# Mixed rows of images 8 to 63 by way of DRAM, in a spectral-convolution tower

## The diff under test

A DRAM tensor `mixed_rows` holds 48 rows of 640 floats for each image: 20 real, 20 imaginary and 8 of zeros. In passes 0 to 15 of each layer SyncE stores a sixteenth of `mixed` there: 16 images, one of the two parts, 10 of the 20 rows, 400 KB; group g of 16 images is complete after pass 4g + 3. Images 8 to 63 then load `tt` as 48 rows of the DRAM tensor; images 0 to 7 load as before. The zero rows are written once, in pass 1 of the first layer. The mix weights of the next layer are loaded in passes 13 to 62; they were loaded in passes 4 to 53.

```diff
+        NEAR, BEHIND = 8, 13
...
                 def load_tt(i, part, rows, n):
+                    if i >= NEAR:
+                        sp.wait_ge(st_m[i // 16], 64 * (layer + 1))
+                        sp.wait_ge(st_pads, 16)
+                        sp.dma_start(tt[i % 2][rows:rows + 48, 0:n],
+                                     m_dram[i, :, part.start * 128:part.stop * 128]).then_inc(ld_tt[i % 2], 16)
+                        return
                     sp.dma_start(tt[i % 2][rows:rows + 2 * MODES, 0:n],
                                  mixed[i:i + GI + 1:GI, :, part, :].rearrange("r k a c -> r k (a c)")).then_inc(ld_tt[i % 2], 16)
...
+                def store_rows(i):
+                    g, r, kw = i // 4, i // 2 % 2, i % 2 * (MODES // 2)
+                    sp.dma_start(m_dram[g * 16:(g + 1) * 16, r * MODES + kw:r * MODES + kw + MODES // 2, :],
+                                 mixed[r * GI + g * 16:r * GI + (g + 1) * 16, kw:kw + MODES // 2, :, :].rearrange("i k a c -> i k (a c)")
+                                 ).then_inc(st_m[g], 16)
...
-                    if layer < LAST and 4 <= i < 4 + MIXS // 2:
-                        load_mix(i - 4)
+                    if layer == FIRST and i == 1:
+                        sp.wait_ge(pads, 1)
+                        sp.dma_start(m_dram[:, 2 * MODES:48, :], lift_sb[0:GI, :].unsqueeze(1).to_broadcast([GI, 8, KHH * 128])).then_inc(st_pads, 16)
+                    if i < 16:
+                        store_rows(i)
+                    if layer < LAST and BEHIND <= i < BEHIND + MIXS // 2:
+                        load_mix(i - BEHIND)
...
+            gp.wait_ge(pe_lift, QUADS)
+            gp.memset(lift_sb[0:GI, :], 0.0).then_inc(pads, 1)
```

More of the change, by code:

```diff
@@ L82, in token_tower @@
 def token_tower(nc, x_rows, x_cols, dft, mix_w, conv_w, conv_b, first_w, fc0_w, fc0_spec, fc1_w, fc1_b, fc2_w, fc2_b,
-                x_dram, h_dram):
+                x_dram, m_dram, h_dram):
     f32 = mybir.dt.float32
@@ L160, in token_tower @@
         st_x = [sem(f"st_x{u}") for u in range(2)]
-        st_h = sem("st_h")
+        st_h, pads, st_pads = sem("st_h"), sem("pads"), sem("st_pads")
+        st_m = [sem(f"st_m{g}") for g in range(4)]
         zeroed, pe_turn, pe_comb, act_comb, dve_cb = sem("zeroed"), sem("pe_turn"), sem("pe_comb"), sem("act_comb"), sem("dve_cb")
@@ L1321 @@
     x_dram = nc.dram_tensor("x_pixels", (IMAGES, 128, 1024), _mybir.dt.float32, kind="Internal").ap()
-    token_tower(nc, *args[:13], x_dram, h_dram)
+    m_dram = nc.dram_tensor("mixed_rows", (IMAGES, 48, KHH * 128), _mybir.dt.float32, kind="Internal").ap()
+    token_tower(nc, *args[:13], x_dram, m_dram, h_dram)
     attention_and_experts(nc, h_dram, *args[13:], out)
```

## The computation

```python
def _spectral_conv(x, w):
    x_ft = jnp.fft.rfft2(x, norm='ortho')
    out = jnp.einsum('bixy,ioxy->boxy', x_ft[:, :, :M1, :M2], w.astype(x_ft.dtype))   # M1 = M2 = 20
    out_ft = jnp.zeros((B, w.shape[1], H, W // 2 + 1), dtype=x_ft.dtype)
    out_ft = out_ft.at[:, :, :M1, :M2].set(out)
    return jnp.fft.irfft2(out_ft, s=(H, W), norm='ortho')
x = coords @ fc0_w + fc0_b                      # 3 -> 32 channels
for sw, cw, cb in ...:                          # 4 layers
    x1 = _spectral_conv(x, sw)
    x2 = jnp.einsum('bchw,oc->bohw', x, cw) + cb[None, :, None, None]
    x = _gelu(x1 + x2)
x = _gelu(x @ fc1_w + fc1_b)
h = (x @ fc2_w + fc2_b)[..., 0]
```

## The kernel as it stood

| | |
|---|---|
| runs | 1908.42, 1905.93, 1914.43 us, median 1908.42 |
| profiled execution | 1916.98 us, span 1915.2 us |
| TensorE matmul busy | 1685.8 us, 88% |
| VectorE busy | 1113.1 us, 58% |
| ScalarE busy | 698.3 us, 36% |
| DMA | 269.26 MB, mean 141 GB/s |

### Its profile

The page is one execution under the profiler, slowest core; times in us unless marked ns, Lnnn a source line. Parts: engine busy times, 40 slices in busy tenths (PEclk is TensorE's granted clock), DMA queues, the critical chain, the costliest instruction groups (busy, mean ns, idle before and its releaser), DMA issues. The chain is left out here.

```text
span 1915.2 us, 99347 instructions
## 1 busy us (share of the span) xinstructions
PE 1685.8 (88%) x44176; PEld 991.8 (52%) x44176; DVE 1113.1 (58%) x1907; ACT 698.3 (36%) x903; POOL 90.8 (5%) x76
## 2 busy tenths in 40 slices
PE   8889999988999999889999999999999477777777
PEld 6766666675555555645555573333333254535353
DVE  5367777754777777467777753333333346464645
ACT  2223333322333333223232324555555234343434
POOL 0000000000000000000000000000000103040404
PEclk9899999989999999899999999999999768586858
DMA  7045545424777776267777623333333200000000
GB/s 229 16 145 168 168 164 171 161 102 139 264 257 258 264 260 236 85 229 257 255 255 257 245 104 112 122 121 122 122 121 117 63 1 12 0 11 0 5 0 5
DMA packets 123764, 269.26 MB, mean 141 GB/s; under 512 B 21149, under 2 KB 71902, under 8 KB 123550
## 3 DMA queue, kind: packets, MB, share of 16 engines
q1 hardware_dynamic: 93358, 159.84, 24.5%
q10 hardware_dynamic: 30320, 108.17, 16.4%
HBM read 138.99 MB, written 102.76 MB: 126 GB/s over the span
## 5 line engine op out<-in xcount | busy, mean ns | idle before, releaser
L518 ACT ACTIVATE b_buf<-ps 128x1024 f32<-128x1024 f32 x256 | 261.6, 1022 | 588.5 <-PE ps L399 588.5
L621 DVE STREAM_TRANSPOSE u_sb<-ps 128x1024 f32<-128x1024 f32 x256 | 312.6, 1221 | 153.3 <-PE ps L362 153.3
L639 DVE STREAM_TRANSPOSE y_sb<-ps 128x512 f32<-128x512 f32 x378 | 248.4, 696 | 252.6 <-PE ps L414 252.6
L399 PEld LDWEIGHTS ps<-consts,u_sb 64*64 64x64 f32 x16384 | 272.2, 136 | 125.9 <-issue 125.9
L399 PE MATMUL ps<-consts,u_sb 64*64 64x64 f32 x16384 | 298.3, 222 | 12.8 <-issue 6.4
L362 PE MATMUL ps<-tt,consts 64*64 64x256 f32 (+1 forms) x2048 | 221.7, 451 | 24.5 <-DMA tt<-mixed 15.8
L629 DVE STREAM_TRANSPOSE x_turned_g<-b_buf 128x512 f32<-128x512 f32 x384 | 242.3, 670 | 0.0
L388 PE MATMUL ps<-x_in,conv_sb 64*64 64x512 f32 x1536 | 208.7, 610 | 24.4 <-DMA x_in<-x_pixels 18.2
L414 PE MATMUL ps<-x_turned_g,consts 32*64 32x256 f32 x6144 | 220.1, 392 | 3.3 <-issue 1.6
L414 PEld LDWEIGHTS ps<-x_turned_g,consts 32*64 32x64 f32 x6144 | 116.4, 132 | 126.4 <-issue 107.7
L424 PEld LDWEIGHTS ps<-consts,y_sb 128*32 128x32 f32 x7560 | 88.8, 112 | 118.3 <-DVE y_sb L639 92.2
(11 more groups left out here) (145 smaller groups left out, 1354.4 us busy)
## 6 DMA issues: line engine op xcount, KB each, us to landing
x_pixels<-b_buf ACTq DMA_DIRECT2D x192, 512.0 KB, 5.8
x_in<-x_pixels SPq DMA_DIRECT2D x192, 512.0 KB, 8.4
mixw<-in_mix_w SPq DMA_DIRECT2D x150, 128.0 KB, 8.3
tt<-mixed SPq DMA_DIRECT2D x256, 60.0 KB
tt<-mixed SPq DMA_DIRECT2D x256, 40.0 KB
mixw<-in_mix_w ACTq DMA_DIRECT2D x10, 640.0 KB, 4.0
x_in<-in_x_cols SPq DMA_DIRECT2D x64, 64.0 KB, 3.6
x_a<-in_x_rows SPq DMA_DIRECT2D x16, 192.0 KB, 3.7
```

Of the source, the lines that this page charges most:

```text
L399: last = mm(x_ps[x * 64:(x + 1) * 64, y, t * 64:(t + 1) * 64], u_sb[y * 64:(y + 1) * 64, t * 128 + x * 64:t * 128 + (x + 1) * 64], inv_h[y ...
L518: act.activation(b_buf[u][:, :], x_f, ACT.Gelu).then_inc(act_b, 1)
L621: dve.transpose(u_sb[:, :].rearrange("p (x o b) -> p o x b", o=C, b=2), u_ps.rearrange("p k (n o q) -> p o (k n) q", o=C, q=4)).then_inc(d ...
L639: last = dve.transpose(y_to[:, :].rearrange("p (k c q) -> p c k q", c=C, q=4)[:, n * 16:(n + 1) * 16], ps[:, banks + 4 * n:banks + 2 + 4 * ...
```

## Timing with the edit

New time over old: 1.0217, so slower.

The changed kernel took 1951.78 us (median of 4 runs, 1951.67 to 1955.45), the kernel before 1911.43 us in 4 runs: the ratio is 1.0217, 95% interval 1.0184 to 1.025. It is slower. The forecast was 1895 us, with a range of 1876 to 1925.

The account below looks back on a forecast made before the run. The prediction took a transfer, the late `x_in` load, to pace the middle of layers 1 and 2. Gains of 20 us and perhaps 1 us in layer 0, less costs of 5 and 3 us, gave -13 us: 1895 us, range 1876 to 1925.

Parts of the forecast that it names:

- The middle of layers 1 and 2 was paced by a transfer, not by TensorE: Middle of layers 1 and 2: passes take 5.0 us, TensorE idles 4 us of each 50, PE waits for `x_in`.
- The old `tt` loads sat on few DMA engines and held up `x_in`: Loads of 40 rows out of two partitions fill few engines; 48 rows from DRAM spread evenly, so `x_in` lands sooner.
- The gain of 20 us, from passes of 4.95 to 4.75 us: Passes 13 to 63 of layers 1 and 2, 102 passes, fall from about 4.95 to 4.75 us: -20 us.
- The stores' cost of 5 us in layers 1 and 2 and none in layers 0 and 3: Sixteen stores a layer add 0.15 us in 32 passes of layers 1 and 2, +5 us; layers 0 and 3 have room.
- The forecast's price by bytes: Each store of 410 KB takes 1.15 us of all DMA engines, at 262 GB/s with a busy share of 0.74.
- 3 us for a mix held up by its late weights: The last mix weights, issued in pass 62, may land late and hold up the mix: +3 us in all.
- The rival named for the other side: `tt` doesn't delay `x_in`; stores' 1.15 us or more lengthens its landing, half reaching 32 passes: +19 us, 1927 us; slower 0.25.

## Review

### Why the prediction was wrong

The main cause of the slower kernel is where its stores read. Each of the 64 stores takes 400 KB out of 16 partitions of SBUF that stand next to each other. With the store's source moved to 16 partitions 8 apart, the same bytes and packets, the kernel took 1881.92 us instead of 1951.78 us, and with partitions 2 apart 1887.22 us. So 65 to 70 us by the medians, or 77 us by the spans of the two profiled executions (1949.9 and 1872.5 us), hang on the choice of partitions. All the stores' cost is 88 us by such spans; it turned a gain of 54 us into a loss of 34 us.

Point by point:

- **The middle of layers 1 and 2 was paced by a transfer, not by TensorE: right.** Before, a pass took 5.0 us with TensorE idle 4 us of 50, and `x_in` landed just as it was wanted. With the change, passes after the storing ones take 4.41 us, TensorE is busy 49.58 of 50 us, and the waits for `x_in` there are gone.
- **The old `tt` loads sat on few DMA engines and held up `x_in`: they held it up, and the few engines fit.** Loading the rows from DRAM, but as 2 x 20 rows as before, brought back 5.0 us a pass and a landing of 8.6 us, at a mean DMA share of 0.75. That some engines were full behind that mean is inferred. The Trainium skill, page DMA: Bandwidth & Descriptors, section Why a DMA increments its semaphore by 16 and not by 1, says that a transfer goes to the largest number of engines up to 16 that divides the outer sizes of both sides; for 2 and 40 that is 2 engines, for 48 and 48 it is 16. By that rule, the trace agrees: 5.0 us a pass with 2 x 20 rows against 4.41 us with 48. No view here shows the engines one by one.
- **The gain of 20 us, from passes of 4.95 to 4.75 us: right in kind, and forecast at less than half its size.** With stores in the first layer alone, layers 1 and 2 took 327.1 and 326.5 us, against 349.8 and 358.2 us: 54 us. The 4.75 us was read from the last passes of layer 1 before, as if TensorE alone set them. But they still had the old `tt` loads. With TensorE busy all but 0.4 us of 50, it is 4.42 us from one convolution to the next late in layer 2.
- **The stores' cost of 5 us in layers 1 and 2 and none in layers 0 and 3: the step that failed.** It came from the bytes at the rate of the other transfers, 1.15 us of all 16 DMA engines a store. With stores in the first layer alone the kernel took 1882.18 us: layers 1, 2 and 3 took 29.8, 29.7 and 8.7 us less, and the first layer is 19.5 us longer than before: 88 us for 64 stores. The packets of SyncE's queue took 114 us of all engines less without 48 of the stores, an estimated 2.4 us a store and twice the forecast's price. That fits the passes: late in layer 2 a pass keeps the engines busy 0.88 of 4.41 us, 3.9 us; with 2.4 us for a store and without the 0.4 us (by bytes) of the mix weights, which come only from pass 13 on, that is an estimated 5.9 us, and at a share of 0.97 it is the 6.1 us measured. The forecast's price by bytes was about right for spread partitions, where the estimate is 1.0 us. (It also let the weights leave all the storing passes of layers 1 and 2; they left passes 4 to 12 alone, a small slip.) In layer 0, DMA was busy only 51% before, and that seemed room enough; in its storing passes it was 87%, and TensorE ran 1568 matmuls in 50 us, where later windows have 2136.
- **Which mechanism:** the bytes themselves are a small part. From partitions 8 apart all stores together cost about 10 us (5.3 us in layer 0, 3.9 and 0.5 us in layers 1 and 2, none in layer 3); of the first layer's 19.5 us, 14 go with the choice of partitions. The length of the packets isn't it: 2560 bytes instead of 25.6 KB, from the same partitions, gave 1957.13 us in one run. The Trainium skill, page SBUF - State Buffer, section Door 1: The DMA port swizzle, states that partitions 0 to 15 reach 4 of 16 ports, and measured 104 GB/s for them, and that 0 to 31 reach 8, with 189 GB/s (both at 1 MiB). By that table 410 KB out of 4 ports are an estimated 3.9 us, and both spread sources, 2 apart and 8 apart, reach 8 ports. By that rule, the trace agrees: the two gave 1887.22 and 1881.92 us and landings of 5.7 and 5.6 us, against 6.8 us. That the way out is shared by groups of exactly four partitions, no run here shows.
- **How a slow store reaches TensorE:** in storing passes the DMA engines are 97% busy at 259 GB/s, `tt` and `x_in`, which stand behind a store on the same queue, come late (waits of 1.55 and 0.79 us in one pass), and the issue of two `tt` loads held SyncE for 3.84 us instead of 0.79 us. That makes passes of 6.1 us. In part the granted clock adds to it. From 860 to 910 us it averaged 0.90 of 2.4 GHz, so part of that window went by at 1.2 GHz; with the source 8 apart the storing window from 810 to 860 us shows 0.99. The windows over the whole tower, the change from 62 to 1536 us and the source 8 apart from 64 to 1460 us, put a size on it:

```profile
62.00:1536.00 1474.00, 1348.62 (x42624) 779.31 (x42624) 863.73 (x1144) 528.51 (x630) 0.00 (x0) 0.96 0.65 194
...
64.00:1460.00 1396.00, 1319.17 (x42624) 767.41 (x42624) 862.43 (x1144) 529.23 (x630) 0.00 (x0) 0.98 0.62 205
```

  The same 42624 matmuls kept TensorE busy 29 us longer, at a lower mean clock (0.96 against 0.98). So of the 78 us between these towers an estimated 29 us are slower matmuls and the other 49 us are idle time.
- **3 us for a mix held up by its late weights: nothing of it came.** With the weights loaded in passes 13 to 62, TensorE was idle 0.74 to 0.76 us ahead of each mix after the first, as in the kernel before.
- **The rival named for the other side was right on the stores and wrong on `tt`.** It put each store's time, read from only 16 partitions, into the landing of `x_in`, and forecast 1927 us. But it took 1.15 us as a store's price, it left out layers 0 and 3, which lost 28 us, and it held that `tt` is not what delays `x_in`, which the run with 2 x 20 rows from DRAM contradicts.

### What to carry to other kernels

Ask of a transfer how it is cut and which partitions of SBUF it touches, not only how many bytes it moves. Here 2 x 20 rows against 48 rows made 5.0 against 4.41 us a pass, and neighbouring partitions against every second one made 1952 against 1887 us. Price a store by the nearest row with the same number and place of partitions, not by the bytes of a transfer over 128 of them. Where the mean DMA share is 0.75 and loads still come late, ask whether some engines are full. A store cut across the free dimension, with many partitions in each piece, would be the thing to try next; no run here tried it.

### What the runs showed of the hardware

- The share of busy DMA engines is no measure of bytes: 0.97 went with 259 GB/s, and 0.93 with 329 GB/s in the run that read partitions 8 apart.
- A store of 400 KB took an estimated 2.4 us of all 16 DMA engines out of 16 neighbouring partitions, and 1.0 us out of 16 partitions 8 apart.
- The engine that issues can be held by its transfers. SyncE was held 3.84 us by two small `tt` loads while stores were under way, where two such loads took 0.79 us late in the layer, with no stores under way.
- Reading rows for one image out of DRAM instead of two SBUF partitions was worth nothing by itself: 5.0 us a pass with 2 x 20 rows either way.
- The store on ScalarE's queue, which the change doesn't touch, landed in 3.7 us (median of all) with the change instead of 5.8 us before it, and in 5.7 us with the rows loaded from DRAM as 2 x 20.
